# First attention: normalisation on GpSimd, products of two units at once, value projections and context load rearranged

**Profiler page.** The page is one execution under the profiler, slowest core; times in us unless marked ns, Lnnn a source line. Parts: engine busy times, 40 slices in busy tenths (PEclk is TensorE's granted clock), DMA queues, the critical chain, the costliest instruction groups (busy, mean ns, idle before and its releaser), DMA issues.

```text
span 586.5 us, 8899 instructions; the slowest of 8 cores (578.8 to 586.5 us)
## 1 busy us (share of the span) xinstructions
PE 454.3 (77%) x3241; PEld 306.2 (52%) x3241; DVE 375.7 (64%) x781; ACT 277.4 (47%) x573; POOL 243.2 (41%) x272
## 2 busy tenths in 40 slices
PE   2499579998867828457788884769898989957996
PEld 1254267885643313213344343346655858846985
DVE  2436368766787998458888883677832336325776
ACT  1346233643441022069888884636655256314441
POOL 2000154652320350017777773487764310032782
PEclk9999869999978975756656656879999999986999
DMA  8592000001930000689999997300043030000000
GB/s 228 154 355 72 0 1 1 1 2 37 336 131 2 0 0 0 213 304 170 172 184 158 179 171 118 143 1 1 0 173 133 2 150 13 2 0 0 1 2 20
DMA packets 74708, 53.20 MB, mean 91 GB/s; under 512 B 69829, under 2 KB 70901, under 8 KB 72616
## 3 DMA queue, kind: packets, MB, share of 16 engines
q1 hardware_dynamic: 74664, 52.63, 35.1%
HBM read 35.58 MB, written 0.26 MB: 61 GB/s over the span
## 4 chain that ended last, share of the span: by engine, by line
PE 42%; DVE 22%; POOL 16%; issue 10%; DMA 5%; ACT 3%; SPq 1%; POOLq 0%; DVEq 0%
POOL arena_b L1373 11%; PE ps L363 10%; DMA arena_c<-in_a_bv 3%; PE ps L2111 3%; PE ps L1269 3%; PE ps L1197 2%; PE ps L2119 2%; PE ps L2073 2%; DVE xn L168 2%; PE ps L629 2%; PE ps L1066 2%; POOL arena_c L151 1%; PE ps L1058 1%; DVE arena_a L971 1%; DVE arena_a L973 1%
## 5 line engine op out<-in xcount | busy, mean ns | idle before, releaser
L1422 DVE TENSOR_SCALAR_CACHE_REDUCE arena_a<-ps,arena_c 128x1024 bf16<-128x1024 f32 x64 | 84.1, 1314 | 13.9 <-PE ps L1508 9.1
L1471 ACT ACTIVATE arena_a<-ps,arena_c 128x1024 f32<-128x1024 f32 x64 | 76.5, 1195 | 1.2 <-DVE arena_a L1422 1.2
L363 PE MATMUL ps<-arena_c_r 128*128 128x256 f32 (+1 forms) x378 | 70.5, 330 | 0.9 <-DVE arena_c_r L536 0.9
L149 POOL TENSOR_SCALAR var_e<-bn_mv 128x2 f32<-128x2 f32 x8 | 1.5, 191 | 161.3 <-DVE bn_mv L161 161.3
L1508 PE MATMUL ps<-arena_c 128*128 128x512 bf16 x128 | 58.6, 579 | 10.5 <-ACT arena_a L1471 9.2
L363 PEld LDWEIGHTS ps<-arena_c_r 128*128 128x128 f32 x378 | 55.7, 208 | 6.2 <-DVE arena_c_r L536 1.1
L1373 POOL TENSOR_SCALAR arena_b<-arena_a,arena_c 128x1024 f16<-128x1024 f32 x32 | 35.8, 1119 | 3.1
L1373 POOL TENSOR_SCALAR arena_b<-arena_a 128x1024 f16<-128x1024 f32 x32 | 33.4, 1045 | 2.5
L1522 PEld LDWEIGHTS ps<-arena_c 128*128 128x128 f16 x512 | 29.5, 104 | 4.0 <-issue 3.9
L1520 PEld LDWEIGHTS ps<-arena_c 128*128 128x128 f16 x352 | 20.7, 104 | 19.6 <-DVE arena_c L1415 13.6
L1522 PE MATMUL ps<-arena_c 128*128 128x16 f16 x512 | 30.9, 173 | 0.0
(11 more groups left out here) (323 smaller groups left out, 1101.5 us busy)
## 6 DMA issues: line engine op xcount, KB each, us to landing
arena_a<-in_m_wa SPq DMA_DIRECT2D x1, 2176.0 KB, 9.2
arena_a<-in_m_wb SPq DMA_DIRECT2D x1, 2176.0 KB, 13.9
arena_b<-in_m_w SPq DMA_DIRECT2D x1, 2176.0 KB, 8.8
ctxT<-in_ctxT SPq DMA_DIRECT2D x1, 2048.0 KB, 11.5
arena_a<-in_m_wa SPq DMA_DIRECT2D x1, 2048.0 KB, 25.3
arena_a<-in_m_wb SPq DMA_DIRECT2D x1, 2048.0 KB, 31.3
arena_a<-in_m_w SPq DMA_DIRECT2D x1, 2048.0 KB, 34.3
arena_a<-in_ctx SPq DMA_DIRECT2D x1, 2048.0 KB, 9.8
```

The costliest lines, as they stand in the source:

```text
L363: m = nc.tensor.matmul(to, a, b, start=start and n == 0, stop=stop and n == 2, **kw)
L1422: nc.vector.tensor_scalar(scaled, score(i, half), nsq[:, j, h:h + 1], start, ALU.mult, ALU.min, accum_out=bias[:, i % 2, half:half + 1]).t ...
L1471: nc.scalar.activation(part(n, half, ex), score(n, half), ACT.Exp, scale=sq[:, j, h:h + 1], bias=bias[:, n % 2, half:half + 1], accum_out= ...
```

**Starting point.**

| What | Before |
|---|---|
| Time, median of 3 (lowest to highest) | 596.62 us (594.02 to 603.57) |
| The profiled execution's own time | 588.24 us |
| Span of its slowest core (cores: 578.8 to 586.5) | 586.5 us |
| Busy PE / DVE / ACT / POOL | 454.3 / 375.7 / 277.4 / 243.2 us |
| PE busy, and granted clock, 14 to 20 us | 3.98 of 6.00 us, 1.00 |
| PE busy, and granted clock, 20 to 30 us | 3.38 of 10.00 us, 1.00 |
| PE busy, and granted clock, 30 to 50 us | 20.00 of 20.00 us, 1.00 |
| PE busy, and granted clock, 70 to 80 us | 4.87 of 10.00 us, 0.50 |
| POOL busy, 70 to 80 us | 8.16 of 10.00 us |
| Transposed context (2048 KB), issue to landing | 11.5 us |
| Third attention's key and value weights (512 KB), issue to landing | 12.5 us |
| Mean of a maximum / copy from PSUM on DVE / exponential | 1219 / 690 / 472 ns |
| ScalarE's table load ahead of the first exponential | 1.28 us, from 12.36 us |

**Task.**

```python
def _L0_xattn_ref(q, k, v):            # q = layernorm(x), k = v = ctx
    qh = q.reshape(b * h, d // h, m)   # b 16, h 8, d 128, m 256: heads split the 128 positions
    kh = k.reshape(b * h, d // h, -1)
    vh = v.reshape(b * h, c // h, -1)
    qk = jnp.einsum('bdm,bdn->bmn', qh, kh) * scale
    sm = jax.nn.softmax(qk, axis=-1)
    ret = jnp.einsum('bmn,bcn->bcm', sm, vh)
...
def _L0_ffn_ref(x, gate_w, gate_b, w1, b1, w2, b2):   # 8 experts, top 2
    logits = x @ gate_w.T + gate_b
    top_vals, top_idx = jax.lax.top_k(logits, TOP_K)
    routing = jax.nn.softmax(top_vals, axis=-1)
    for e in range(E):
        h = x @ w1[e].T + b1[e]
        x_glu = h[:, 0::2]
        x_lin = h[:, 1::2]
        y = x_glu * jax.nn.sigmoid(1.702 * x_glu) * (x_lin + 1.0)
        out = out + (y @ w2[e].T + b2[e]) * we[:, None]
...
def _L2_xattn_ref(x, cond, Wq, bq, Wkv, bkv, Wp, bp):
    kv = (cond @ Wkv + bkv).reshape(1, -1, 2, H, hd)   # cond = ctx, 16 x 128 rows
    ...
```

**Change tried.** In the first attention the four normalisations of a unit move from VectorE to GpSimd, and the reciprocal of a unit follows the maximum of the next one. The exponentials' table is loaded ahead. A unit's two turned halves are released to their copies apart; four places hold turned units instead of one, and the products of two units are issued together, on other rows of the result than before (units of the same parity are now neighbours). Of the value projections five follow the scores of units 1 to 5, the sixth comes before the last product, and the last two are in the expert layer, ahead of its layer norm's transposes, in two PSUM banks. The context, the key and value weights and the value bias have a wait of their own and are loaded first, then the expert layer's small inputs, its weights, and the rest of the third attention's. The rounding of the first three weight blocks and the preparation of the biases move from the expert layer into the attention's last steps; GpSimd takes two rests ahead of the layer norm and the next only after it. The zeroing for the keys moves into GpSimd's part of the attention. In the diff, cut to its core, `fill` is set for the first expert layer alone.

```diff
@@ -211,22 +210,27 @@
 
 
 
+        ahead = {}
+
         def l0_attention():
-            PAIRS, PT = T * PER // 2, PER // 2
-            PLACES = 3
-            take = carve(B, 2080, B_WORDS)
+            UNITS_, PT = T * PER // 2, PER // 2
+            PLACES, TURNED_PLACES = 3, 4
+            take = carve(B, 2080, HALVES_AT)
             q = take([T, 2, D])
             kt, vt, vt_eo = take([T, D]), take([KB, TOK]), take([KB, 2, TOK])
-            prob, probT = take([PLACES, 4, D]), take([2, KB, D])
-            nmax, sums, rinv = take([PAIRS, 4]), take([PAIRS, 4]), take([PAIRS, 4])
+            nmax, sums, rinv = take([UNITS_, 4]), take([UNITS_, 4]), take([UNITS_, 4])
             even_odd, scale_eo = take([2]), take([2, T])
+            wide = carve(C, 0, 8192)
+            prob, probT = wide([PLACES, 4, D]), wide([TURNED_PLACES, 2, KB, D])
+            table_in = take([4])
             in_ = load(0, sem("a0_in"), (even_odd, d["even_odd"]), (kt, d["a0_ctx"]), (vt, d["a0_ctxT"]), order=0)
-            q_made, sc_made, mx, ex, nm = sem("a0_q"), sem("a0_scores"), sem("a0_max"), sem("a0_exp"), sem("a0_normed")
-            tr, cp_v, cp_a = sem("a0_prob_transposed"), sem("a0_copied_v"), sem("a0_copied_a")
+            q_made, sc_made, mx, ex, rec, nm = (sem("a0_" + n) for n in ("q", "scores", "max", "exp", "reciprocals", "normed"))
+            tr_v, tr_a, cp_v, cp_a = sem("a0_turned_for_v"), sem("a0_turned_for_a"), sem("a0_copied_v"), sem("a0_copied_a")
             pv, masked = sem("a0_products"), sem("a0_values_masked")
 
             SC, TR, PV = 0, 4, 7
-            TURN, PRODUCT = 2, 3
+            TURN = 2
+            VALUES_FROM = 1
 
             def vector(vs):
                 eng = vs.eng
@@ -239,29 +243,26 @@
 
                 for t in range(T):
                     for e in range(2):
-                        last = nc.vector.tensor_scalar(q[:, t, e, :], x_res[:, t, :], bn_mv[:, t, 0:1], scale_eo[:, e, t:t + 1],
-                                                       ALU.subtract, ALU.mult)
-                    last.then_inc(q_made, 1)
-                for i in range(PAIRS + PRODUCT):
-                    if i < PAIRS:
+                        nc.vector.tensor_scalar(q[:, t, e, :], x_res[:, t, :], bn_mv[:, t, 0:1], scale_eo[:, e, t:t + 1],
+                                                ALU.subtract, ALU.mult).then_inc(q_made, 1)
+                for i in range(UNITS_ + TURN):
+                    if i < UNITS_:
                         eng.wait_ge(sc_made, i + 1)
                         s = SC + 2 * (i % 2)
                         nc.vector.tensor_reduce(nmax[:, i, :], ps[:, s:s + 2, :].rearrange("p b (m n) -> p (b m) n", n=D),
                                                 axis=AX.X, op=ALU.max, negate=True).then_inc(mx, 1)
+                    if 0 <= i - 1 < UNITS_:
+                        eng.wait_ge(ex, i)
+                        nc.vector.reciprocal(rinv[:, i - 1, :], sums[:, i - 1, :]).then_inc(rec, 1)
                     n = i - TURN
-                    if 0 <= n < PAIRS:
-                        eng.wait_ge(tr, n + 1)
-                        after(eng, pv, n)
-                        nc.vector.tensor_copy(probT[:, 0, :, :].rearrange("p a b -> p (a b)"), ps[:, TR, :]).then_inc(cp_v, 1)
-                    if i < PAIRS:
-                        eng.wait_ge(ex, i + 1)
-                        vs.mark(nc.vector.reciprocal(rinv[:, i, :], sums[:, i, :]))
-                        vs.wait()
-                        for r in range(4):
-                            to = prob[:, i % PLACES, r, :]
-                            last = nc.vector.tensor_scalar(to, to, rinv[:, i, r:r + 1], None, ALU.mult)
-                        last.then_inc(nm, 1)
-                eng.wait_ge(pv, PAIRS)
+                    if n >= 0:
+                        eng.wait_ge(tr_v, n + 1)
+                        after(eng, pv, n // 2 - 1)
+                        nc.vector.tensor_copy(probT[:, n % TURNED_PLACES, 0, :, :].rearrange("p a b -> p (a b)"),
+                                              ps[:, TR, :]).then_inc(cp_v, 1)
+                    if i == UNITS_:
+                        ahead["m0_biases"](vs)
+                eng.wait_ge(pv, UNITS_ // 2)
                 nc.vector.tensor_tensor(x_res[:], x_res[:], ps[:, PV, :].rearrange("p (t c) -> p t c", t=T), ALU.add).then_inc(x_done, 1)
 
             def gpsimd(gs):
@@ -276,24 +277,40 @@
                 for e in range(2):
                     nc.gpsimd.tensor_copy(vt_eo[:, :, e, :].rearrange(halves, e=2, c=ROWS)[:, :, :, e, :],
                                           vt.rearrange(halves, e=2, c=ROWS)[:, :, :, e, :]).then_inc(masked, 1)
+                for i in range(UNITS_):
+                    if i in (3, 5):
+                        keys_zero((i - 3) // 2)
+                    eng.wait_ge(rec, i + 1)
+                    for r in range(4):
+                        to = prob[:, i % PLACES, r, :]
+                        last = nc.gpsimd.tensor_scalar(to, to, rinv[:, i, r:r + 1], 1.0, ALU.mult, ALU.mult)
+                    last.then_inc(nm, 1)
 
             def scalar(ss):
                 eng = ss.eng
-                for i in range(PAIRS + TURN):
-                    if i < PAIRS:
+                nc.scalar.activation(table_in, neg_half[:, 0:4], ACT.Exp)
+                for i in range(UNITS_ + TURN):
+                    n = i - TURN
+                    if n >= 0:
+                        eng.wait_ge(tr_a, n + 1)
+                        after(eng, pv, n // 2 - 1)
+                        nc.scalar.activation(probT[:, n % TURNED_PLACES, 1, :, :].rearrange("p a b -> p (a b)"), ps[:, TR + 1, :],
+                                             ACT.Copy).then_inc(cp_a, 1)
+                    if i < UNITS_:
                         eng.wait_ge(mx, i + 1)
-                        after(eng, tr, i - PLACES + 1)
+                        after(eng, tr_a, i - PLACES + 1)
                         for r in range(4):
                             last = nc.scalar.activation(prob[:, i % PLACES, r, :],
                                                         ps[:, SC + 2 * (i % 2) + r // KB, r % KB * D:(r % KB + 1) * D], ACT.Exp,
                                                         bias=nmax[:, i, r:r + 1], accum_out=sums[:, i, r:r + 1])
                         last.then_inc(ex, 1)
-                    n = i - TURN
-                    if n >= 0:
-                        eng.wait_ge(tr, n + 1)
-                        after(eng, pv, n)
-                        nc.scalar.activation(probT[:, 1, :, :].rearrange("p a b -> p (a b)"), ps[:, TR + 1, :], ACT.Copy).then_inc(cp_a, 1)
-                        values_scalar(ss, n)
+                    if VALUES_FROM < i <= VALUES_FROM + VALUES_IN_L0 - 1:
+                        values_scalar(ss, i - 1 - VALUES_FROM)
+                    if i == UNITS_:
+                        ahead["m0_round"](eng, 0)
+                        ahead["m0_round"](eng, 1)
+                ahead["m0_round"](eng, 2)
+                values_scalar(ss, VALUES_IN_L0 - 1)
 
             def tensor(ts):
                 eng = ts.eng
@@ -302,13 +319,12 @@
                 def unit(i):
 
                     t, rest = divmod(i, PT)
-                    two, e = divmod(rest, 2)
+                    e, two = divmod(rest, 2)
                     return t, e, [slice(2 * ROWS * pair, 2 * ROWS * (pair + 1)) for pair in (2 * two, 2 * two + 1)]
 
                 def scores(i):
                     t, e, pairs = unit(i)
-                    if i % PT == 0:
-                        eng.wait_ge(q_made, t + 1)
+                    eng.wait_ge(q_made, 2 * t + e + 1)
                     after(eng, ex, i - 1)
                     for mb in range(KB):
                         for n, rows in enumerate(pairs):
@@ -318,36 +334,39 @@
 
                 def turn(i):
                     eng.wait_ge(nm, i + 1)
-                    after(eng, cp_v, i)
-                    after(eng, cp_a, i)
-                    for n in range(2):
+                    for n, (mine, copied, before) in enumerate(((tr_v, cp_v, i), (tr_a, cp_a, i))):
+                        after(eng, copied, before)
                         for nb in range(KB):
                             for mb in range(KB):
                                 m = nc.tensor.transpose(ps[:, TR + n, nb * D + mb * P:nb * D + (mb + 1) * P],
                                                         prob[:, i % PLACES, n * KB + mb, nb * P:(nb + 1) * P], ident[:])
-                    m.then_inc(tr, 1)
-
-                def product(i):
-                    t, e, pairs = unit(i)
-                    if i == 0:
+                        m.then_inc(mine, 1)
+
+                def product(j):
+
+                    if j == 0:
                         eng.wait_ge(masked, 4)
-                    eng.wait_ge(cp_v, i + 1)
-                    eng.wait_ge(cp_a, i + 1)
+                    eng.wait_ge(cp_v, 2 * j + 2)
```

(138 more changed lines are left out.)

**Predicted.** The first attention was taken as bound by TensorE's wait for a bias up to 26.6 us, then by full TensorE. 596.6 - 15 (first attention) - 5 (next stage), and a little for a warmer clock, gave 576 us; predicted 575, 564 to 584.

**Outcome.** New time over old: 1.0187, so slower.

The changed kernel takes 605.45 us (median of 5, 601.92 to 616.60) against 595.81 us before (median of 5). The ratio is 1.0187, with a 95% interval of 1.0136 to 1.0238: slower by about 11 us by the ratio, where 20 us less were forecast. The ratio leaves out executions in which the cores of one die ran slower, at a lower granted clock, than those of the other.

The account below looks back on a forecast made before the run.

Parts of the forecast that it names:

- The units with a value projection stay bound by TensorE's work: First attention, after the bias wait: TensorE is full, a unit takes 4.79 us, 1.72 us of it projection, 0.99 us product.
- The context and its weights loaded first, so that the first projection starts earlier, 7 us: First attention's start: first value projection at about 16 us instead of up to 26.6 us, counted as 7 us saved.
- the 15 us forecast for the whole first attention: First attention: earlier start, two projections fewer, faster products and part of the table load together save 15 us.
- Products of two units in half the time, 4 us: First attention: products of two units on four groups of columns take about half their time, 8 x 0.5 = 4 us.
- GpSimd's normalisations off the bound, at 1.6 us for a unit's four tiles: First attention: four tiles at 0.40 us each on GpSimd take 1.6 us a unit and do not bound it.
- the way in which I expected a slower kernel: First attention: GpSimd's tiles take about 1.3 us beside VectorE, units over 5.5 us, GpSimd the bound, time 600 us.
- Two projections moved out of the stage, 3.4 us: First attention: two value projections leave it, saving 3.4 us, and fit under the next stage's layer norm.
- the table of the exponentials loaded ahead, part of 1.3 us: First attention: loading the exponentials' table ahead gives 1.3 us, partly hidden.
- Five microseconds in the next stage: From x to logits: 6.3 us instead of 11.6, with normalised x at 0.84 instead of 2.62 us and bias preparation off the path.

**Why the prediction was wrong.**

The main cause of the measured outcome is an order in ScalarE's program. The value projections share one PSUM bank, and each waits until the one before is copied out. The change issues a projection one unit earlier but leaves its copy at the end of ScalarE's iteration, behind a copy and four exponentials that wait for turning and scores which TensorE issues just ahead of the next projection. That closes a loop over both engines in each unit. With that copy alone moved to the head of the iteration, the kernel took 579.74 us, 0.9722 of the kernel before, where the change as made stands at 1.0187: 28 us for two lines. That time lies inside the range that I had given for the change, 564 to 584 us.

- **The units with a value projection stay bound by TensorE's work. This is the step that failed.** The forecast took 4.79 us for such a unit, 1.72 us of it the projection, and let it get shorter by half a product, which makes about 4.3 us; it had no term for a wait. I did not put the projection's wait for its bank against the new order on ScalarE. A unit took 9.6 to 10.8 us on the slowest core. In one of 10.78 us, of the 6 us more than before, 3.9 are TensorE at half speed (7.70 us for projection, scores and turning instead of 3.80) and 3.1 its wait, less the 1.0 us of a product that went elsewhere. With the copy moved ahead the units took 3.8 and 4.8 us, 4.3 us on average, as the estimate by TensorE's work has it.
- **The wait does double harm.** TensorE waited 3 us in each unit, and the same four records took 3.78 us instead of 1.72. With 6 us of useless products put into the wait a unit stayed at 9.8 to 10.8 us and the records were back at 1.72 us; with 2.6 us of them the records took 1.98 us, units fell to 6.9 to 8.2 us and x was ready 9.6 us sooner, though the effect on the whole time stays open. So in this kernel the slow running follows from the waiting. The Trainium skill, "TensorE: Matmul & The Clock Gate", Part 1, "What's actually happening", says that the slow state is TensorE's default and activity releases it. The lengths in the two runs with added products agree with that; the granted clock of the changed kernel does not show it everywhere, as it reads 1.00 from 30 to 40 us, where the records took 3.78 us.
- **The context and its weights loaded first, so that the first projection starts earlier, 7 us.** Right as to its mechanism: the first projection began at 16.4 to 18.4 us on all cores. With the copy ahead, loading in the old order made the first attention 6.7 us longer and the kernel 4 us by the medians, 8 us by the ratios. But the wait that I read before, to 26.6 us, was that of the slowest core; the others began between 19.9 and 24.8 us. So the 15 us forecast for the whole first attention were too many for most cores: even with the copy ahead it ended 9.5 us sooner by the median of the cores (61.8 to 52.3 us).
- **Products of two units in half the time, 4 us.** Right: two units' products took 1.00 us, where one unit's had taken 0.99 us.
- **GpSimd's normalisations off the bound, at 1.6 us for a unit's four tiles.** Right for the units with a projection; behind the last unit they stand in the chain, with 2.04 us. GpSimd was also the way in which I expected a slower kernel, at 1.3 us a tile, which no run shows. A tile took 0.484 us. With the normalisations put back on VectorE the kernel was at 1.0133 of the kernel before (1.0045 to 1.0222), which the change's 1.0187 can't be told from. The slower time came by another way than the one I named.
- **Two projections moved out of the stage, 3.4 us, and the table of the exponentials loaded ahead, part of 1.3 us.** No run undoes either alone, so their shares stay open. The chain from the addition to x to the choice of experts holds neither of the moved projections, as forecast.
- **Five microseconds in the next stage, by a faster normalised x and the preparation of the biases moved away.** Right: from the addition to x to the choice of experts it was 12.27 us and is 6.92 us, and the normalised x takes 0.75 us where it took 2.62 us and 0.84 us were forecast. This is why 16.5 us lost in the first attention (median of the cores, 61.8 to 78.2 us) became 11 us at the end.

**What to carry to other kernels.**

When a task that fills a gap of one engine is moved a step earlier, move the release of its buffer too, and check it on the releasing engine's program order: list what stands ahead of the release, and ask whether any of it waits for what the filling engine issues just ahead of the next fill. In the kernel before, and with the copy moved ahead, the single buffer held nothing up, because its release needed only work of the step before. Price such a wait on TensorE with what it brings along: here 3.1 us of waiting came with 3.9 us of slow running in one unit.

**What the runs showed of the hardware.**

- The granted clock of the windows does not show all slow running. For the changed kernel, core 6 (us, then busy time of PE, PEld, DVE, ACT, POOL, then PEclk, DMA share, GB/s):

```profile
30.00:40.00 10.00, 6.92 (x20) 3.59 (x19) 1.89 (x3) 3.00 (x10) 3.58 (x5) 1.00 0.96 315
...
50.00:60.00 10.00, 6.92 (x21) 3.76 (x20) 1.89 (x3) 3.00 (x10) 3.58 (x5) 0.51 0.01 3
```

  TensorE is busy 6.92 us in both. In each the scores take 2.01 us, the turning 1.91 us, and a projection of 3.78 us begins (at 38.50 and 58.64 us); one says 1.00, the 2.4 GHz level, and the other 0.51, the 1.2 GHz level. The length of like instructions told it in both, the clock's column in one. The difference stays unexplained.
- A product of 512 float32 columns stands as two records of 592 ns, which overlap: four records of a projection's two products take 1.72 us, so one product costs 0.86 us.
- The landing of a 1 KB bias at the end of a group of loads varied by 6 us between cores of one execution: from 20.0 to 26.4 us when it stood behind the broadcast biases. Right behind the context, in the changed kernel and issued 3 us earlier, it came at 16.3 to 18.3 us.
